# Loads ahead of two stage barriers, TensorE across the second, and a new interleaving of norm tiles, Q units and q stores

## The diff under test

Loads ahead of the first barrier: three chunks of w1 and the first half of the quantized x are loaded at the end of A, into buffers whose old users are done. Ahead of the second barrier the first 512 columns of xn, the cosine table, the shift terms g9 and two blocks of Q weights are loaded at the end of H; the buffers are placed anew so that each lies over dead ones, and xnr is cut into four. The first four FFN1 units now run side by side, chunk by chunk of w1. TensorE no longer waits at the second barrier, it only counts itself in. In L the Q units start at once and the norm tiles begin four units later, 64 tiles spread over 57 units' time (two halves, quarters of a unit being the clock of the schedule); h has 7 buffers in place of 8. A q unit has one store in place of four, in 4 buffers in place of 2, and q's DRAM layout changes; F loads a group of q by four DMAs in place of one. The final statistics of h are collected in two halves. Clearing of H's semaphores moves to F.

```diff
--- before.py
+++ after.py
@@ -57,7 +57,7 @@
     xq1_sc = scr("xq1_sc", [NT, 128, D], BF16)
     k_sc = scr("k_sc", [NKV, 128, T], BF16)
     v_sc = scr("v_sc", [NT, 128, 1024], BF16)
-    q_sc = scr("q_sc", [32, 128, T], BF16)
+    q_sc = scr("q_sc", [16, 2, 128, T], BF16)
     at_sc = scr("at_sc", [NT, 128, 4096], BF16)
     h_sc = scr("h_sc", [NT, 128, DI], F32)
     xq2_sc = scr("xq2_sc", [NT, 128, NOC * 128], BF16)
@@ -116,8 +116,8 @@
     pa = ExitStack()
     wv = sb(pa, "wv_sb", [128, ND * 1024], BF16)
     wk = sb(pa, "wk_sb", [128, ND * 1024], BF16)
+    xld = [sb(pa, f"xld{j}", [128, D], F32) for j in range(3)]
     xng = [sb(pa, f"xng{j}", [128, ND * 512], BF16) for j in range(2)]
-    xld = [sb(pa, f"xld{j}", [128, D], F32) for j in range(3)]
     xnbf = [sb(pa, f"xnbf{j}", [128, D], BF16) for j in range(2)]
     xq8 = [sb(pa, f"xq8{j}", [128, D], I8) for j in range(2)]
     xqst = [sb(pa, f"xqst{j}", [128, D], BF16) for j in range(2)]
@@ -144,9 +144,10 @@
 
     ph = ExitStack()
     xq1b = sb(ph, "xq1b", [128, ND * T], BF16)
-    w1b = [sb(ph, f"w1b{j}", [128, ND * 1024], F8) for j in range(2)]
     wch1 = [sb(ph, f"wch1_{j}", [128, 2048], F32) for j in range(3)]
+    w1b = [sb(ph, "w1b0", [128, ND * 1024], F8)]
     w18 = [sb(ph, f"w18_{j}", [128, 2048], I8) for j in range(2)]
+    w1b.append(sb(ph, "w1b1", [128, ND * 1024], F8))
     b1b = [sb(ph, f"b1b{j}", [128, 1024], F32) for j in range(2)]
     gbc = [sb(ph, f"gbc{j}", [128, 1024], F32) for j in range(2)]
     abuf = [sb(ph, f"abuf{j}", [128, 4096], F32) for j in range(2)]
@@ -162,18 +163,20 @@
 
 
     pl = ExitStack()
-    xnr = sb(pl, "xnr", [128, ND * T], BF16)
-    wqb = [sb(pl, f"wqb{j}", [128, ND * 256], BF16) for j in range(2)]
-    cosq = sb(pl, "cosq_sb", [128, T], F32)
+    xnr = [None] + [sb(pl, f"xnr{j}", [128, ND * 512], BF16)
+                    for j in range(1, 4)]
     sinq = sb(pl, "sinq_sb", [128, T], F32)
     rqa = sb(pl, "rqa", [128, 1024], F32)
     rqb = sb(pl, "rqb", [128, 1024], F32)
-    qst = [sb(pl, f"qst{j}", [128, 1024], BF16) for j in range(2)]
-    ga = [sb(pl, f"ga{j}", [128, 2048], F32) for j in range(8)]
+    wqb = [sb(pl, f"wqb{j}", [128, ND * 256], BF16) for j in range(2)]
+    cosq = sb(pl, "cosq_sb", [128, T], F32)
+    xnr[0] = sb(pl, "xnr0", [128, ND * 512], BF16)
+    g9 = sb(pl, "g9", [128, 2048], BF16)
+    qst = [sb(pl, f"qst{j}", [128, 1024], BF16) for j in range(4)]
+    ga = [sb(pl, f"ga{j}", [128, 2048], F32) for j in range(7)]
     g8 = [sb(pl, f"g8{j}", [128, 2048], I8) for j in range(2)]
     gjunk = sb(pl, "gjunk", [128, 2048], I8)
     x2p = [sb(pl, f"x2p{j}", [128, 2048], BF16) for j in range(4)]
-    g9 = sb(pl, "g9", [128, 2048], BF16)
     m9 = sb(pl, "m9", [128, NT * 128], BF16)
     gst = sb(pl, "gst", [128, 32], F32)
     pQ = [pst(pl, f"pQ{j}", [128, 1024], F32) for j in range(2)]
@@ -227,6 +230,20 @@
 
 
     NW1 = 64
+
+    def w1_chunk(s, m):
+        if m >= 3:
+            s.wait_ge(S("h_w1a"), m - 2)
+        bp, c = m // 8, m % 8
+        s.dma_start(out=wch1[m % 3][:],
+                    in_=w1_h[bp, :, c * 2048:(c + 1) * 2048]
+                    ).then_inc(S(f"h_w{m % 3}"), 16)
+
+    def xq_load(s, q):
+        s.dma_start(out=xq1b[:, q * 8192:(q + 1) * 8192]
+                    .rearrange("p (qt f) -> p qt f", qt=4),
+                    in_=xq1_sc[4 * q:4 * q + 4].rearrange("qt d f -> d qt f")
+                    ).then_inc(S(f"h_x{q}"), 16)
 
     def A_sync(s):
...
@@ -275,6 +292,14 @@
         while n < NW1:
             w1load(n)
             n += 1
+        s.wait_ge(S("a_q"), NT)
+        for m in range(3):
+            w1_chunk(s, m)
+        for q in range(2):
+            s.wait_ge(S("a_vmm"), 32)
+            for j in range(2):
+                s.wait_ge(S(f"a_st{j}"), 16 * 4)
+            xq_load(s, q)
         s.wait_ge(S("a_gs"), 96)
         barrier(s, 1)
 
...
-            w1_chunk(m)
         b1_row(0)
-        for q in range(4):
-            s.dma_start(out=xq1b[:, q * 8192:(q + 1) * 8192]
-                        .rearrange("p (qt f) -> p qt f", qt=4),
-                        in_=xq1_sc[4 * q:4 * q + 4].rearrange(
-                            "qt d f -> d qt f")
-                        ).then_inc(S(f"h_x{q}"), 16)
-            if q == 0:
-                for m in range(3, 8):
-                    w1_chunk(m)
+        for m in range(3, 8):
+            w1_chunk(s, m)
+        for q in range(2, 4):
+            xq_load(s, q)
         b1_row(1)
         g_row(0)
         for m in range(8, 11):
-            w1_chunk(m)
+            w1_chunk(s, m)
         g_row(1)
         m, c2, ct = 11, 0, 0
...
                 ct += 1
+        s.wait_ge(S("h_mm"), 7 * NT)
+        s.dma_start(out=xnr[0][:].rearrange("p (dc t) -> p dc t", dc=ND),
+                    in_=xn_sc[:, :, 0:512]).then_inc(S("l_xn0"), 16)
+        s.wait_ge(S("h_w1t"), 64)
+        s.dma_start(out=cosq[:], in_=cosq_h[:, :]).then_inc(S("l_cs"), 16)
+        s.wait_ge(S("l_z9"), 1)
+        for h in range(4):
+            cols = slice(h * 2048, (h + 1) * 2048)
+            p0 = 32 * h
+            s.dma_start(out=g9[p0:p0 + 3, :], in_=gsp_sc[0:3, 0, cols]
+                        ).then_inc(S("l_g9"), 16)
+            s.dma_start(out=g9[p0 + 3:p0 + 5, :], in_=gsp_sc[0:2, 0, cols]
+                        ).then_inc(S("l_g9"), 16)
+            s.dma_start(out=g9[p0 + 5:p0 + 6, :], in_=gsp_sc[0:1, 0, cols]
+                        ).then_inc(S("l_g9"), 16)
+            s.dma_start(out=g9[p0 + 6:p0 + 9, :], in_=gsp_sc[0:3, 1, cols]
+                        ).then_inc(S("l_g9"), 16)
         barrier(s, 2)
 
     def H_pe(t):
-        for u in range(NUH):
+        def product(u, dc):
+            bp, qt = u // NT, u % NT
+            for nb in range(2):
+                ins = t.matmul(pF[u % 4][:, nb * 512:(nb + 1) * 512],
+                               xq1b[:, qt * D + dc * 128:
+                                    qt * D + (dc + 1) * 128],
+                               w1b[bp % 2][:, dc * 1024 + nb * 512:
+                                           dc * 1024 + (nb + 1) * 512],
+                               start=(dc == 0), stop=(dc == ND - 1))
+            if dc == ND - 1:
+                ins.then_inc(S("h_mm"), 1)
+
+        t.wait_ge(S("h_x0"), 16)
+        for c in range(8):
+            t.wait_ge(S("h_w1t"), c + 1)
+            for u in range(4):
+                product(u, 2 * c)
+                product(u, 2 * c + 1)
+        for u in range(4, NUH):
             bp, qt = u // NT, u % NT
             if bp == 0 and qt % 4 == 0:
                 t.wait_ge(S(f"h_x{qt // 4}"), 16)
-            if u >= 4:
-                t.wait_ge(S("h_ev"), u - 3)
+            t.wait_ge(S("h_ev"), u - 3)
             for dc in range(ND):
                 if qt == 0 and dc % 2 == 0:
                     t.wait_ge(S("h_w1t"), bp * 8 + dc // 2 + 1)
-                for nb in range(2):
-                    ins = t.matmul(pF[u % 4][:, nb * 512:(nb + 1) * 512],
-                                   xq1b[:, qt * D + dc * 128:
-                                        qt * D + (dc + 1) * 128],
-                                   w1b[bp % 2][:, dc * 1024 + nb * 512:
-                                               dc * 1024 + (nb + 1) * 512],
-                                   start=(dc == 0), stop=(dc == ND - 1))
-            ins.then_inc(S("h_mm"), 1)
+                product(u, dc)
             if u == W2T_U - 8:
                 t.wait_ge(S("h_w2w"), 1)
                 t.wait_ge(S("h_ev"), u)
                 t.matmul(pF[(u + 1) % 4][:, 0:1], onesf[:], w2s[:, 3:4],
                          start=True, stop=True).then_inc(S("h_w2mm"), 1)
                 t.wait_ge(S("h_w2w"), 2)
-        barrier(t, 2)
...
                 c += 1
+            if u == 112:
+                v.wait_ge(S("h_w1t"), 64)
+                v.memset(g9[:], 0.0).then_inc(S("l_z9"), 1)
+            if u == 123:
+                collect(0)
+            if u == 127:
+                terms_of(0)
         for u in range(NUH - 4, NUH):
             stats(u)
...
@@ -862,6 +919,11 @@
             if u > W2T_U and c < 16:
                 w2_store(c)
                 c += 1
+            if u == 118:
+                g.wait_ge(S("h_w1t"), 64)
+                for b in range(2):
+                    g.dma_start(out=wqb[b][:], in_=wq_h[b]
+                                ).then_inc(S(f"l_wq{b}"), 16)
         for u in range(NUH - 6, NUH):
             weigh(u)
             h_store(u)
@@ -878,29 +940,34 @@
 
     NS = 64
     NQ = 64
-    LEAD = 4
-    NSLOT = NS + 7
+    NP_L = 4 * NQ + 12
+    q_unit = [(b, tb) for tb in range(4) for b in range(2)] \
+        + [(b, tb) for b in range(2, 16) for tb in range(4)]
+    q_b_last = [max(u for u, x in enumerate(q_unit) if x[0] == b)
+                for b in range(16)]
+    half_p = [16 + hs * 228 // 128 for hs in range(2 * NS)]
+    half_at = {p: hs for hs, p in enumerate(half_p)}
```

(299 more changed lines are left out.)

27 lines of the change are left out of this document (6 added, 21 removed).

## What the kernel has to compute

```python
xn = layernorm(x)                                   # per core: x is [2048, 2048] f32
# attention: W_in gives v, k (8 heads of 128), q (32 heads of 128)
q = q * cos + rotate_half(q) * sin;  k likewise     # rope
s = causal_softmax(q @ k.T / sqrt(128)) @ v @ W_out.T
# FFN, inner size 8192, ternary weights, activations quantized to int8 levels per row
h = gelu(silu(bitlinear158(xn, w1, b1)))
h = layernorm(h) * ln_g + ln_b                      # over 8192
g = silu(bitlinear158(h, w2, b2))                   # starts with rms_norm and act_quant of h
y = x + s * g
```

## The kernel as it stood

| what | value |
|---|---|
| profiled execution, time / span of its slowest core | 4326.5 / 4324.9 us |
| busy share: PE, DVE, ACT, POOL | 88%, 61%, 49%, 26% |
| last K matmul of A ends / first FFN1 matmul | 448.9 / 503.2 us |
| last FFN1 matmul ends | 1386.0 us |
| first Q matmul on the chain / last | 1469.8 / about 2100 us |
| first matmul of F on the chain | 2167.2 us |
| one Q unit without norm work, at the end of L | 6.91 us |
| PE busy in 1386-1470, 1470-1560, 1560-2030 | 11.1 of 84, 85.6 of 90, 416.0 of 470 us |
| granted TensorE clock in the same stretches | 0.52, 0.95, 0.92 |
| DMA share and rate in 1560-2030 | 0.73, 206 GB/s |

### Profiler output for the unedited kernel

One profiled execution on the slowest core, in us unless ns is written; L12 is line 12 of the kernel. 1 busy time (PEld: TensorE's weight loads), 2 busy tenths in 40 slices (PEclk: granted clock), 3 DMA queues, 4 the chain that ended last, 5 costly groups with the idle time before them and its releaser, 6 DMA issues.

```text
span 4324.9 us, 69152 instructions; the slowest of 8 cores (4274.6 to 4324.9 us)
## 1 busy us (share of the span) xinstructions
PE 3827.4 (88%) x22491; PEld 1983.0 (46%) x22804; DVE 2659.4 (61%) x3668; ACT 2116.4 (49%) x3015; POOL 1142.5 (26%) x1152
## 2 busy tenths in 40 slices
PE   1678599999998598888699999999999989979998
PEld 1334244444443133333355555555656555644444
DVE  3563366666686577767377777777777666631211
ACT  3665165556433355555355555556556555630000
POOL 0133044444445022222122222222222222220100
PEclk9889799999999699999799999999999999989999
DMA  9997777777574777777656655666565644448653
GB/s 228 301 307 266 237 284 273 274 274 275 197 239 169 244 220 201 207 202 202 211 192 200 202 183 196 207 191 201 199 204 186 173 162 152 140 149 234 171 148 99
DMA packets 238615, 908.37 MB, mean 210 GB/s; under 512 B 51476, under 2 KB 92692, under 8 KB 178744
## 3 DMA queue, kind: packets, MB, share of 16 engines
q1 hardware_dynamic: 193784, 731.91, 52.1%
q0 software_dynamic: 44480, 172.00, 14.1%
HBM read 747.98 MB, written 197.75 MB: 219 GB/s over the span
## 4 chain that ended last, share of the span: by engine, by line
PE 74%; DMA 11%; DVE 4%; issue 3%; DVEq 2%; SPq 2%; ACT 1%; ACTq 1%; POOL 1%; POOLq 0%
PE pF L691 20%; PE pM L1455 19%; PE pO L1750 9%; PE pQ L1001 5%; PE pTp L1414 5%; PE pAV L1433 5%; PE pS L1396 5%; DMA q_sc<-qst 3%; DMA w1c<-w 2%; PE pV L476 2%; PE pK L495 1%; DMA wch<-w 1%; DMA at<-at_sc 1%; DMA gbt<-lnb 1%; PE pG L959 1%
## 5 line engine op out<-in xcount | busy, mean ns | idle before, releaser
L1455 PE MATMUL pM<-w2b,x2q 128*128 128x512 fp8e4 x4096 | 1043.3, 380 | 21.9 <-DMA w2b<-w2t_sc 18.6
L691 PE MATMUL pF<-w1b,xq1b 128*128 128x512 fp8e4 x4096 | 891.4, 381 | 42.2 <-DMA xq1b<-xq_sc 33.7
L1625 ACT ACTIVATE Pp<-pS,nmx 128x1024 bf16<-128x1024 f32 (+7 forms) x768 | 663.2, 866 | 500.7 <-DVE nmx L1491 426.3
L1491 DVE TENSOR_REDUCE nmx<-pS 128x1 f32<-128x1024 f32 (+3 forms) x512 | 572.5, 1118 | 185.0 <-PE pS L1396 136.4
L691 PEld LDWEIGHTS pF<-w1b,xq1b 128*128 128x128 bf16 x4096 | 401.7, 98 | 531.1 <-issue 52.7
L1455 PEld LDWEIGHTS pM<-w2b,x2q 128*128 128x128 bf16 x4096 | 375.2, 98 | 298.4 <-issue 31.2
L1001 PE MATMUL pQ<-xnr,wqb 128*128 128x512 bf16 x1993 | 483.0, 395 | 5.2 <-issue 3.3
L1750 PE MATMUL pO<-wob,at 128*128 128x512 bf16 x2007 | 442.0, 380 | 33.5 <-DMA at<-at_sc 31.3
L1680 POOL TENSOR_TENSOR otm<-oev,rbc 128x512 f32<-128x512 f32 x128 | 166.5, 1301 | 1099.3 <-DMA rbc<-r_sc 1090.2
L840 POOL TENSOR_TENSOR abuf<-abuf,gbc 128x1024 f32<-128x1024 f32 x128 | 301.6, 2357 | 441.0 <-DVE hst L738 439.0
L1414 PE MATMUL pTp<-identb,Pp 128*128 128x128 bf16 x4352 | 348.8, 219 | 0.0
(11 more groups left out here) (154 smaller groups left out, 4680.8 us busy)
## 6 DMA issues: line engine op xcount, KB each, us to landing
wch<-w SPq DMA_DIRECT2D x192, 1024.0 KB, 9.1
x2q<-xq_sc SPq DMA_DIRECT2D x64, 2048.0 KB, 9.5
w1c<-w SPq DMA_DIRECT2D x64, 1024.0 KB, 12.5
h_sc<-abuf POOLq DMA_DIRECT2D x128, 512.0 KB, 4.1
ga<-h_sc SPq DMA_DIRECT2D x64, 1024.0 KB, 7.0
rbc<-r_sc SPq DMA_DIRECT2D x128, 512.0 KB, 7.5
xq_sc<-x2p SPq DMA_DIRECT2D x64, 512.0 KB, 6.2
xld<-x SPq DMA_DIRECT2D x16, 1024.0 KB, 11.1
```

The lines of the kernel that those rows point to most:

```text
L691: ins = t.matmul(pF[u % 4][:, nb * 512:(nb + 1) * 512], xq1b[:, qt * D + dc * 128: qt * D + (dc + 1) * 128], w1b[bp % 2][:, dc * 1024 + nb ...
L1455: ins = t.matmul(pM[:], x2q[u % 2][:, oc * 128:(oc + 1) * 128], w2b[db % 2][:, oc * 512:(oc + 1) * 512], start=(oc == 0), stop=(oc == NOC ...
L1491: v.tensor_reduce(nmx[w % 4][:, o:o + 1], pS[n % 2][:, 0:cols], AX.X, ALU.max, negate=True).then_inc(S("f_mx"), 1)
L1625: ins = s.activation(Pp[n % 3][:, i * 512:i * 512 + cols], pS[n % 2][:, i * 512:i * 512 + cols], AF.Exp, bias=nmx[w % 4][:, o:o + 1], accu ...
```

## A guess before measuring

TensorE stands still for loads at both barriers; in L its floor is 540 us, with VectorE close to the limit. 35 (first barrier) + 97 (second barrier and L) - 3 (F) = 129 us, so 4185 us, range 4150 to 4240.

## Timing with the edit

Run time went down by 2.8%.

The changed kernel takes 4198.4 and 4199.6 us where the kernel before takes 4313.3; the ratio is 0.972, with a 95% interval of 0.9647 to 0.9793. The profiled execution took 4198.35 us, the span of its slowest core 4196.8.

A forecast was written before the change was run, and what follows sets the result against it.

The forecast's parts named there:

- that of the first barrier: Start of FFN1: early w1 chunks and x move its start from 503.2 to near 465 us; 35 us taken.
- that of L: Second barrier through stage L: L's last store moves from 2113 to near 2006 us, some 107, less 10: 97 us.
- the mechanism in L: Stage L: GpSimd's wait for q stores, 291 of 400 us, held rope and TensorE back; it goes.
- The forecast start: Second barrier: two units run at once (14 us), the third waits for xn's second block and starts at 1432 us.
- VectorE as its limit: Stage L: VectorE comes close to the limit, some 9.2 us per unit; 555 to 570 us from 1432.
- 10 us for contention: Stage L: the same bytes move in less time, so DMA contention takes 10 us off the 107 us gain.
- 3 us of loss: Stage F: four loads per q group in place of one cost 3 us.

## Review

### Why the prediction was right

The forecast was 4185 us, 128 us below the old time; the time is 4198.4 to 4199.6, 114 to 115 below 4313.3. By the medians over the cores of the profiled executions the last matmul starts 131 us earlier. The direction and the size were right, and so was the mechanism in L (the Q stage), GpSimd held by the q stores. Two terms were off: that of the first barrier was too large by 10 us and that of L too small by 8. That these two errors nearly cancel is luck.

**The main cause.** The old kernel's Q stage was held back by having only two buffers for finished q units. GpSimd waited 291 of 400 us for a q store to land, VectorE's rope waited 74.9 us for GpSimd, and TensorE waited for the shift that VectorE does behind rope: 50.4 of its 54 idle us in 1560 to 2030 us. The proof is the kernel before with a third buffer and no other edit. It took 4252.4 to 4263.3 us (0.985 of before), and the time from FFN1's last matmul to the last Q matmul fell from 702.5 to 629.4 us, 73 of the change's 105. The stretch behind it, up to the first matmul of the output projection O, grew by 17 us at the same time, so the last matmul started 69 us earlier, of the change's 131. A second run, also with the four stores merged into one, took 4246.3 and 4262.4 us, no clear difference: with three buffers the count of stores doesn't matter. In the changed kernel the same loss is mended twice. With four stores and two buffers put back there, the stretch grew by only 19.4 us. There a store was issued 2.0 us after its data were ready (median), against 7.1 in the kernel before, where it stood behind a load that waited for ScalarE. That fits the new order of the queue as the second mend, but the order was not tried alone.

**The other 32 us of the stretch** come mostly with the loads ahead of the second barrier. Without them, and with TensorE waiting at the barrier, the stretch was 625.3 us against 597.5, so they are worth 28. That variant is also within 4 us of the old kernel with a third buffer (629.4), which is within the spread of the cores. So no gain of the new interleaving of norm tiles shows once q has its buffer.

**TensorE crossing the barrier** brought nothing by itself, and the forecast had put no price on it alone. I let two units run ahead and then had the third wait for xn's second block, 46 us after FFN1's end; it came 53.4 us after. With TensorE waiting at the barrier again the third unit started 52.3 us after FFN1's end and the kernel took 4194.3 to 4220.8 us. The forecast start was 7 us too early, the wait named was right.

**The step that failed in L: VectorE as its limit.** I summed VectorE's work to some 9.2 us per unit while tiles and units overlap, above TensorE's sum, and so gave L 555 to 570 us from the third unit. From 1480 to 1940 us the changed kernel's TensorE is busy for 456 of 460 us and VectorE for 411, about 8 us per unit. The shifts, peaks and rope products that I summed come to 8.2 us per unit; the last 1 us was an allowance for scales and drains, and it doesn't show in what was measured. TensorE is the limit; from the third unit (1416.4 us) to the last matmul it took 549 us. From FFN1's end to L's last store the slowest core took 53.4 + 549 + 11.4 = 614 us, where I had 46 + 562 + 12 = 620.

**The step that failed on DMA in L:** I took off 10 us for contention. The DMA share rose from 0.73 to 0.90 and the rate from 206 to 252 GB/s, and h loads took 8.3 us to land in place of 6.6 (medians), yet no wait of TensorE for them shows. With this and the limit, Q's part (97 us) was too small: the medians say 105.

**The mis-sized term at the first barrier.** I took 35 us for the early chunks and x, from a start of FFN1 at 503.2 us. That was a misreading: the first FFN1 matmul of the kernel before ran at 486.0 us, 37.1 after the end of the last K matmul, and 28 matmuls were done by 503.2. In the changed kernel it ran at 466.9 us, as forecast near 465, 16.0 after the end of K. So the start moved by 21 us, and the gaps behind it went from 6.9 us to 5.2. By the medians the stretch from the last K matmul to the last FFN1 matmul fell by 24.6 us, and with the loads put back behind the barrier it grew again by 20.8 (4215.1 to 4225.6 us). The remaining five w1 chunks did keep pace: the first 160 matmuls ran without a gap. TensorE then stood 5.2 us for VectorE to read out the second unit's result, behind VectorE's own wait of 9.4 us for the next chunk.

**F**, the stage of attention and FFN2, was given 3 us of loss for its four q loads; from Q's end to O's start it is 3.0 us longer. The agreement shows little. With one load per group and the old stores put back in the changed kernel this stretch was 9.6 us shorter, and it grew by 16 to 17 us in two runs that left F alone (a third q buffer in the old kernel, loads behind the second barrier in the changed one). What sets it is open.

**The clock.** In 1560 to 2030 us the old kernel was granted 0.92 of full speed on average. TensorE stood 6.4 us until 1772.6 us, and from 1773 to 1778 us the granted clock was 0.50, the lower of the two levels (1.2 and 2.4 GHz); by 1790 to 1810 it was 1.00 again. With the third buffer alone TensorE no longer stood there and was granted 1.00. So a part of the 73 us is clock. An estimate from TensorE's busy time and weight loads (416.0 us for 2011 before, 460.7 us for 2364 with the third buffer): the old kernel's work of these 470 us takes 400 us with the buffer, and of the 70 us saved 46 are waits and 24 the clock. The Trainium skill, "TensorE: Matmul & The Clock Gate", section "HAM oscillation — how this bites in real kernels", describes waits on DMA between groups of matmuls that bring the low clock back. Here the waits were for VectorE, and the clock fell all the same.

### What to carry to other kernels

When an engine's longest wait is for its own output buffer to be stored, ask first whether that wait is passed on. In the old kernel it reached rope and TensorE; in the changed kernel with the old stores GpSimd waited 259.5 us, of which 18.5 reached rope, and the stretch lost 19 us. If it is passed on, try one more buffer before reordering the stage: here a third buffer alone gave 73 of the 105 us. Look in the store's queue for what stands ahead of it; a load that waits for another engine delays a store that could have gone. When an engine is let across a barrier, ask what its first work behind it waits for: if the same load lands later than the barrier opens plus the work done ahead, the crossing brings nothing, and loads have to come forward. And read the first matmul of a stage from the matmuls themselves: a piece of the chain can start at the last of several gaps.

### What the runs showed that I had not expected

- Two mends of one loss don't add: the buffer in the old kernel gave 73 us, its removal from the changed one cost 19.4.
- DMA engines 90% busy at 252 GB/s over 460 us did not hold TensorE back (456 us busy).
- From the last Q matmul to O's first, the medians ran from 1760 to 1786 us among kernels that have the same products there. What sets it was not tried.
- TensorE's idle time in the old Q stage stood behind the shift, and not behind rope, though rope was what waited for GpSimd.
